# Two heads' score matmuls interleaved row half by row half, with the mask matmuls behind them

## The diff under test

The loop over the parity becomes the innermost one, so that neighbouring score matmuls belong to different partition halves. The two mask matmuls of a piece come after all its score matmuls, where each used to follow the score matmuls of its parity. The value and denominator matmuls get a flag that only lifts a check of accumulation groups while the program is built.

```diff
-                        for par in range(2):
-                            base = par * 64
-                            for a in range(na):
-                                kb = 2 * kbp + a
-                                ca = qt + kb
-                                lhsT = KTd[base:base + 64,
-                                           kv * CTX + ca * 128:
-                                           kv * CTX + ca * 128 + 128]
-                                for he in range(2):
+                        for a in range(na):
+                            kb = 2 * kbp + a
+                            ca = qt + kb
+                            for he in range(2):
+                                for par in range(2):
+                                    base = par * 64
+                                    lhsT = KTd[base:base + 64,
+                                               kv * CTX + ca * 128:
+                                               kv * CTX + ca * 128 + 128]
                                     hg = kv * 4 + 2 * he + par
                                     col = par * 512 + a * 256 + he * 128
...
-                            if edge:
-                                moff = 0 if kbp == 0 else 512
+                        if edge:
+                            moff = 0 if kbp == 0 else 512
+                            for par in range(2):
                                 S.do("tensor",
                                      lambda e, ps=ps, par=par, moff=moff: e.matmul(
                                          ps[:, par * 512: par * 512 + 256],
...
-                                     stop=(rel == NREL - 1), tile_position=tp),
+                                     stop=(rel == NREL - 1), tile_position=tp,
+                                     skip_group_check=True),
```

## The program it belongs to

```python
q = (x @ Wq.T).reshape(b, s, 16, 64)
k = jnp.repeat((x @ Wk.T).reshape(b, s, 4, 64), 4, axis=2)
v = jnp.repeat((x @ Wv.T).reshape(b, s, 4, 64), 4, axis=2)
scores = jnp.einsum('bqhd,bkhd->bhqk', q, k) * SCALE
scores = 30.0 * jnp.tanh(scores / 30.0)
mask = (j <= i) & (j > i - 1024)
scores = jnp.where(mask, scores, NEG)
p = jax.nn.softmax(scores, axis=-1)
o = jnp.einsum('bhqk,bkhd->bqhd', p, v).reshape(b, s, 1024)
return o @ Wo.T
```

## Baseline

| what | before |
|---|---|
| time, median of 2 runs | 1814.11 us (1808.9 to 1819.32) |
| time of the profiled execution / its span | 1815.95 us / 1814.3 us |
| score matmuls, first to last start | 182.9 to 899.7 us |
| score matmuls, count and mean | 2304, 235 ns |
| mask matmuls, count and mean | 256, 329 ns |
| TensorE / ScalarE busy, 500 to 700 us | 143.73 us / 153.53 us of 200 us |
| granted TensorE clock, 300 to 310 us / 600 to 610 us | 0.67 / 0.83 |

### One profiled run, no edit

One profiled execution on the slowest core, in us unless ns is written; L12 is line 12 of the kernel. 1 busy time (PEld: TensorE's weight loads), 2 busy tenths in 40 slices (PEclk: granted clock), 3 DMA queues, 4 the chain that ended last, 5 costly groups with the idle time before them and its releaser, 6 DMA issues. The chain is left out here.

```text
span 1814.3 us, 23954 instructions; the slowest of 8 cores (1790.8 to 1814.3 us)
## 1 busy us (share of the span) xinstructions
PE 1201.7 (66%) x8095; PEld 652.0 (36%) x8196; DVE 581.8 (32%) x751; ACT 744.9 (41%) x668; POOL 226.9 (13%) x277
## 2 busy tenths in 40 slices
PE   5893577777676767676760079906777899267770
PEld 2441345455454545454530034402232344123220
DVE  0346334445455545454544500111001100212101
ACT  1231688888686868787700023301001133111100
POOL 1000000000100101101021100090000000530404
PEclk9897666678777878787875589957777799699775
DMA  9999432223233433344337422401212023332301
GB/s 150 225 249 292 111 92 84 82 73 103 79 100 91 95 98 94 100 94 100 82 103 149 131 76 76 146 17 66 74 69 87 18 77 104 111 132 82 134 23 46
DMA packets 127062, 186.69 MB, mean 103 GB/s; under 512 B 11104, under 2 KB 93024, under 8 KB 122848
## 3 DMA queue, kind: packets, MB, share of 16 engines
q1 hardware_dynamic: 103632, 131.14, 26.1%
q0 software_dynamic: 23312, 54.01, 11.4%
HBM read 161.53 MB, written 35.65 MB: 109 GB/s over the span
## 5 line engine op out<-in xcount | busy, mean ns | idle before, releaser
L532 PE MATMUL spsP<-QT,KTd 64*128 64x128 bf16 x2304 | 184.9, 235 | 226.1 <-ACT Tst L549 156.1
L549 ACT ACTIVATE Tst<-spsP 128x1024 f32<-128x1024 f32 x256 | 262.2, 1024 | 120.9 <-PE spsP L540 91.7
L1040 PE MATMUL f1ps<-x2bf,w1b 128*128 128x512 bf16 x1003 | 224.9, 384 | 94.4 <-PEq L84 93.1
L1086 PE MATMUL f2ps<-hT,w2b 128*128 128x512 bf16 x1004 | 281.5, 446 | 4.5 <-issue 1.5
L568 ACT ACTIVATE Pst<-Tst,cm 128x4608 bf16<-128x4608 f32 x64 | 264.7, 4136 | 13.5 <-ACT Tst L555 13.3
L624 DVE RECIPROCAL den_sb<-pvd 128x256 f32<-128x256 f32 x64 | 112.5, 1758 | 299.2 <-PE pvd L608 299.2
L532 PEld LDWEIGHTS spsP<-QT,KTd 64*128 64x128 bf16 x2304 | 100.3, 99 | 268.0 <-issue 251.8
L1113 ACT CAST t_bf<-x 128x512 bf16<-128x512 f32 x32 | 19.8, 617 | 406.8 <-DVE x L1106 406.8
L1040 PEld LDWEIGHTS f1ps<-x2bf,w1b 128*128 128x128 bf16 x1024 | 101.2, 99 | 218.2 <-issue 100.8
L1086 PEld LDWEIGHTS f2ps<-hT,w2b 128*128 128x128 bf16 x1024 | 115.0, 112 | 174.1 <-issue 93.1
L1053 ACT ACTIVATE hT<-f1ps,b_sb 128x512 bf16<-128x512 f32 x128 | 88.0, 687 | 135.8 <-PE f1ps L1040 129.5
(11 more groups left out here) (80 smaller groups left out, 884.2 us busy)
## 6 DMA issues: line engine op xcount, KB each, us to landing
qin<-w1T SPq DMA_DIRECT2D x64, 512.0 KB, 6.6
qin<-w2T SPq DMA_DIRECT2D x64, 512.0 KB, 6.1
w2b<-w2q_t SPq DMA_DIRECT2D x32, 1024.0 KB, 4.8
w1b<-w1q_t SPq DMA_DIRECT2D x64, 256.0 KB, 2.6
w1q_t<-qout POOLq DMA_DIRECT2D x32, 256.0 KB, 4.3
r1d<-r1f POOLq DMA_DIRECT2D x64, 128.0 KB, 6.0
w2q_t<-qout POOLq DMA_DIRECT2D x32, 256.0 KB, 5.5
outT<-x POOLq DMA_DIRECT2D x4, 2048.0 KB, 7.8
```

Of the source, the lines that this page charges most:

```text
L532: sp=last_in_bank: e.matmul(ps[:, col:col + 128], lhsT, rhs, start=st, stop=sp),
L549: lambda e, ps=ps, kbp=kbp: e.activation(Tst[:, kbp * 1024:(kbp + 1) * 1024], ps[:, 0:1024], AF.Tanh, scale=1.0 / 240.0),
L1040: lambda e, dc=dc, nt=nt, wslot=wslot, pslot=pslot: e.matmul(f1ps[pslot][:, :], w1b[wslot][:, dc * 128:(dc + 1) * 128], x2bf[:, dc * 1024 ...
L1086: lambda e, fc=fc, nt=nt, wslot=wslot, pslot=pslot: e.matmul(f2ps[pslot][:, :], w2b[wslot][:, fc * 128:(fc + 1) * 128], hT[:, fc * 1024 + ...
```

## Expected

The prediction took TensorE's serial path through both masked pieces to bound each group: 0.73 us saved a group, 34 us in 47 groups plus 7 us in 17, cut from 41 to some 36 us, giving 1779 us, range 1758 to 1808 us.

## On the chip

The kernel now needs 2.3% less time.

The changed kernel takes 1770.91 us (median of 11 runs) against 1811.34 us for the kernel before: a ratio of 0.9772 with a 95% interval of 0.9749 to 0.9794. It is 2.3% faster. The profiled execution took 1767.06 us; its slowest core, core 0, spanned 1765.4 us.

What follows compares the result with a forecast made beforehand.

Steps and rivals of the forecast that it cites:

- TensorE closes the loop of a group, through both masked pieces: In a steady 10.55 us group, ScalarE idles 0.88 to 0.93 us waiting for TensorE's serial path, which holds both masked pieces.
- The unmasked pieces gain nothing: Unmasked pieces of eight scores already take 0.41 us, about what four take (0.39), so the new order should not shorten them.
- The first piece saves 0.43 us, the fifth 0.3 us: Masked pieces of a group: about 0.43 us saved of the first's 1.08 us, some 0.3 of the fifth's 0.84 us.
- The saving comes from the two halves running side by side: In the masked first piece, eight scores across both partition halves should need what four of one half do, 0.33 us.
- ScalarE's idle time, less the hand-over, can give back all of it; 34 us in the groups with an output slice, 7 us in those before: Idle 0.88 to 0.93 us less 0.15 us hand-over covers 0.73 us a group: 47 groups up to 34 us, 17 earlier 7.
- A little is lost to stalls and clock, so 36 of 41 us: Over all groups, a deduction for stalls and clock takes the upper sum of 41 us to some 36 us saved.
- The strongest way to the other side, the lower clock: TensorE, idle more often, gets the lower clock longer; value and output matmuls stretch beyond the saving, giving about 1825 us.

## Review

### Why the prediction was right

The main cause: a mask matmul no longer stands between the score matmuls of the two head parities, which shortens both masked pieces of a group, and these lie on the path that ScalarE waits for. With the masks moved alone, the scores left in their old order and the value matmuls without their flag, the kernel took 1773.32 us, a ratio of 0.9757 to the kernel before (0.9714 to 0.9801), the same within the interval as the full change at 0.9772; with the interleaving alone, in the pieces that have no mask, it took 1814.76 us, a ratio of 0.9992 (0.9971 to 1.0013).

The steps, one by one:

- *TensorE closes the loop of a group, through both masked pieces.* Right. ScalarE's wait for the masked first piece fell from 91.7 to 55.9 us on the slowest cores, and the median group from 10.50 to 10.53 us, by core, to 9.76 or 9.77 us.
- *The unmasked pieces gain nothing.* Right. They took 0.41 us before and 0.40 us after, and interleaving only them changed no time.
- *The first piece saves 0.43 us, the fifth 0.3 us.* Right: 1.08 to 0.65 us and 0.84 to 0.54 us at the full clock.
- *The saving comes from the two halves running side by side.* Half right. With all scores of a masked piece computed on one half, so that they could not overlap, the first piece still fell to 0.87 us: 0.21 us of the 0.43 came from having the masks together and 0.22 us from the overlap; of the fifth piece's 0.30 us it was 0.20 and 0.10 us. In time, that kernel took 1788.55 us, a ratio of 0.9851 (0.9822 to 0.9880), and of the 41.7 us between the first and the last exponential 26.1 us were kept without the overlap. So the larger part of the gain is one that the prediction did not name. The terms of its sum held both parts all the same, since 0.33 us for four scores included the pause before the mask: the starts of two scores of one half lie 55 ns apart, but from the last score's start to the mask's are 149 ns, so about 0.1 us is the change to the full-height matmul. The Trainium skill, "TensorEngine Tiling (Array Packing)", section Tiling Modes, says that a change of the tiling mode drains the engine; the trace shows a pause there that fits, about 0.1 us, but not whether the engine is empty in it, because its ends of matmuls are modelled.
- *ScalarE's idle time, less the hand-over, can give back all of it; 34 us in the groups with an output slice, 7 us in those before.* Right in sum: the distances between the exponentials together fell by 41.7 us (median of the cores), on core 2 by 43.3 us, of which 8.2 us in the first 16 and 35.1 us in the other 47. The form was different. On core 2 45 of the 63 distances are under 10.2 us, most of them 9.77 us, ScalarE's own time, and 12 stay at 10.5 to 10.95 us, and gained only 1.0 us all together against the same groups before.
- *A little is lost to stalls and clock, so 36 of 41 us.* This was the mis-sized term. The loss by the clock is real, in the 12 groups that stayed long. But the five distances that contain a wait for the layer-norm sums got shorter by 8.2 us together on core 2 (88.7 to 80.5 us), more than 0.73 us each, and the other 30 by 26.0 us, 0.87 us each. Loss and surplus about cancel, so that the undiminished sum came out is in part luck: the measured medians differ by 40.4 us, the prediction from its median before by 35. Because of the deduction the larger chance, 0.50, went to a change within 2%; the full 41 us are 2.3% of the time before, which is what was measured.
- *The strongest way to the other side, the lower clock.* It did not come as feared. Between 375 and 630 us the granted clock on core 2 rose from 0.78 to 0.82, although TensorE was busy for 166 us in place of 186. But the lower level goes with the groups that gained nothing: where the value and denominator matmuls ran at it throughout they took 3.98 us in one group, in the neighbouring one at the full level 2.09 us, and on core 2 all 12 groups of 10.5 to 10.95 us are of the first kind and still make ScalarE wait (1.04 us in this one); no group of at most 9.9 us is.

What is left for TensorE to give in this stage is small: with the masks left out of the computation the kernel took 1764.23 us, a ratio to the kernel before of 0.9717 (0.9688 to 0.9747), and, as with the masks, no group but the first (9.71 us) was shorter than 9.76 us, which ScalarE's tanh and exponential set.

### What to carry to other kernels

Where matmuls on half of the partitions alternate with full-height ones, keep the full-height ones together. Here, at the full clock level, one between the halves kept them from running side by side, and cost a pause of about 0.1 us on the way in (149 ns from the last score's start to the mask's, against 55 ns between scores) and nearly as much on the way out (205 ns from the last mask's start to the next score's, against 119 ns between the two masks). Look for this where the piece lies on the path that closes the loop, and read the floor of the loop first: here ScalarE's own 9.77 us left only 0.76 us to gain in a group of 10.53 us, so TensorE's 0.73 us could pay in full, and taking the masks away altogether paid little more (1764.23 against 1770.91 us). A saving on TensorE can also shift where its lower clock falls, so read the distances of many groups, not of one.

### What the runs showed of the hardware that was not expected

TensorE ran score matmuls of the two partition halves side by side although all of one half stood ahead of the other in the program. In an unmasked piece of the kernel before, the eight start in four pairs: the two of a pair start 14 ns apart and the pairs 56 to 66 ns apart (the first two matmuls at 608.474 and 608.488 us). With the masks moved and the old order kept, eight scores took 0.34 us until the mask, against 0.55 us when all lay on one half and started 55 to 67 ns apart one by one. The trace does not name the half of a matmul; that a pair holds one of each half follows from this comparison. The Trainium skill, "TensorE: Matmul & The Clock Gate", part Packing small matmuls, says that matmuls start and end strictly in program order. Read that way the old order would have put the second four behind the first four; the measurement differs, and it decides here for the starts of the two row halves.

The other finding is the swing of the clock. Before, a steady group with an output slice had most of its value and denominator matmuls at the lower level and what followed at the full one, group after group of about 10.5 us. After the change, on core 2, 12 groups of 10.5 to 10.95 us had the lower level through all of these matmuls; the 28 groups of at most 9.9 us had the full level through all of them (13) or through a part (15). What decides which kind a group becomes was not tried.
